# The last layer's second FFN product with tokens on partitions, its norm in the layers' block, and matmuls of zeros in the last unit

## The diff under test

In the last layer the second FFN product has its operands exchanged: the hidden tile (hd) is the stationary operand and w2 the moving one, so the result has tokens on partitions. Three matmuls ahead of it put the state and the bias b2 into the same accumulation. Tile 0's result lies in a bank of the projections, tile 1's in one of the scores. Statistics, root, centring, scaling with the residual, and the store come into the block of the layers; those of tile 0 stand in the last body among the work of unit 11, and the block of the last norm is gone. In unit 11, TensorE also multiplies zeros (128x128 by 128x512, bf16): two matmuls ahead of the centring, one ahead of the variance, four ahead of the gates, two ahead of the second product. The core of the diff:

```diff
@@ -106,10 +106,8 @@
             build_mixer(nc, mixer, sb, sem, bank, first, zeros_b, ones_mean, eps_col, xt, xs, wts, loaded, x, w_in_t, first_in,
                         w_out_t, consts, w_qk, w_v, w_o, w_1, w_2, q_scale, k_scale, cols_in, rope, mask_in)
         with ExitStack() as layers:
-            build_layers(nc, layers, sb, sem, psum, bank, ident, ones_mean, eps_col, xs, wts, loaded, w_qk, w_v,
+            build_layers(nc, layers, sb, sem, psum, bank, ident, zeros_b, xt, out, ones_mean, eps_col, xs, wts, loaded, w_qk, w_v,
                          w_o, w_1, w_2, split_hi, split_done)
-        with ExitStack() as last:
-            build_last(nc, last, sb, sem, psum, ident, eps_col, xt, xs, out)
 
 
 def qk_columns(k):
@@ -678,6 +682,11 @@
     TR, PJ = turns(BODY_TRANSPOSES), turns(BODY_PROJECTIONS)
     tr_free = {"qk": qk_evac, "p": p_evac, "o": o_evac}
     pj_free = {"qk": roped, "v": v_evac}
+
+
+
+    def y(t):
+        return (proj_bank[PJ["v", UNITS - 1, 1][0]] if t == 0 else score_bank[0])[:, 0:P]
 
     def shifted(state, t):
 
@@ -771,6 +780,10 @@
             sync.wait_ge(sc_mm[1], n + 1)
             w1_piece(layer + 1, 1)
             w2_piece(layer + 1)
+        for t in range(TILES):
+            sync.wait_ge(y_out, t + 1)
+            sync.dma_start(out[0, t * P:(t + 1) * P, :], res[:, t, :]).then_inc(stored, 16)
+        sync.wait_ge(stored, 16 * TILES)
 
     @block.gpsimd
     def _(pool):
@@ -837,6 +850,33 @@
 
     @block.tensor
     def _(pe):
+
+
+        def keep_busy(n, count):
+            if n == UNITS - 1:
+                for _ in range(count):
+                    nc.tensor.matmul(proj_bank[PJ["v", n, 0][0]], zeros_b[:, 0:P], zeros_b[:, :], start=True, stop=True,
+                                     skip_group_check=True)
+
+
+        def last_out(n):
+            layer, t = n // 2, n % 2
+            pe.wait_ge(loaded["w2"][layer % 2], 16 * (layer // 2 + 1))
+            if t == 0:
+                pe.wait_ge(v_evac[1], UNITS)
+            low, high = slice(0, DH), slice(DH, P)
+            nc.tensor.matmul(y(t)[:, low], xs[:, 2 * layer + 1, t * P:t * P + P], ident[:, low], start=True, stop=False,
+                             skip_group_check=True)
+            nc.tensor.matmul(y(t)[:, high], xs[high, 2 * layer + 1, t * P + 1:t * P + 1 + P], ident[high, high], start=False, stop=False,
+                             skip_group_check=True)
+            nc.tensor.matmul(y(t), cols[:, layer, C_B2:C_B2 + 1].to_broadcast([P, P]), ident[:, :], start=False, stop=False,
+                             skip_group_check=True)
+            keep_busy(n, 2)
+            pe.wait_ge(h_done, n + 1)
+            for c in range(HC):
+                mm = nc.tensor.matmul(y(t), hd[:, c, :], w2[:, layer % 2, c, :], start=False, stop=(c == HC - 1), skip_group_check=True)
+            mm.then_inc(f_mm, 1)
+
         def project_qk(n, k):
 
             layer = n // 2
@@ -956,7 +996,9 @@
             layer = n // 2
             if g == 0:
                 pe.wait_ge(loaded["wo"][layer % 2], 32 * (layer // 2 + 1))
-                if n:
+                if n == UNITS - 1:
+                    pe.wait_ge(h_done, n)
+                elif n:
                     pe.wait_ge(state_ready, n)
             pe.wait_ge(o_evac[g], n + 1)
             for k in range(4 * g, 4 * g + 4):
@@ -967,12 +1009,14 @@
 
 
         def norm_centre(n):
+            keep_busy(n, 2)
             pe.wait_ge(res1, n + 1)
             nc.tensor.matmul(f_bank[:, 0:P], centre[:, :], shifted(2 * (n // 2) + 1, n % 2), start=True, stop=True,
                              skip_group_check=True).then_inc(f_mm, 1)
 
 
         def norm_var(n):
+            keep_busy(n, 1)
             pe.wait_ge(f_act, N_ACT * n + A_SQUARED)
             nc.tensor.matmul(f_bank[:, P:2 * P], ones_mean[:, :], fq[:, :], start=True, stop=True,
                              skip_group_check=True).then_inc(f_mm, 1)
@@ -989,6 +1033,7 @@
             return mm
 
         def ffn_gates(n):
+            keep_busy(n, 4)
             pe.wait_ge(loaded["w1"][n // 2 % 2], 32 * (n // 4 + 1))
             pe.wait_ge(f_norm, n + 1)
             if n % 2 == 0:
@@ -1005,6 +1050,9 @@
 
         def ffn_out(n):
             layer = n // 2
+            if layer == DEPTH - 1:
+                last_out(n)
+                return
             pe.wait_ge(loaded["w2"][layer % 2], 16 * (layer // 2 + 1))
             pe.wait_ge(h_done, n + 1)
             for c in range(HC):
@@ -1151,6 +1199,15 @@
             nc.scalar.activation(fr[:, :], fr[:, :], ACT.Exp, scale=-0.5).then_inc(f_act, 1)
 
 
+        def last_root(n):
+            t = n % 2
+            if n // 2 < DEPTH - 1:
+                return
+            act.wait_ge(y_stats, 2 * t + 2)
+            nc.scalar.activation(rstd_y[:, t:t + 1], mv_y[:, t, 1:2], ACT.Ln, bias=eps_col[:, 0:1]).then_inc(y_root, 1)
+            act.wait_ge(y_root, 2 * t + 1)
+            nc.scalar.activation(rstd_y[:, t:t + 1], rstd_y[:, t:t + 1], ACT.Exp, scale=-0.5).then_inc(y_root, 1)
+
         def gelu_table(n):
             load_table(nc, act, GELU_SET)
 
@@ -1207,6 +1264,8 @@
                 inverse_norms(n, 0)
                 squares(n, 2)
                 evac_v(n, 1)
+            if live(n - 2):
+                last_root(n - 2)
             if live(n - 1):
                 norm_square(n - 1)
             if live(n):
@@ -1320,8 +1379,31 @@
             ins.then_inc(h_done, 1)
 
 
+
+        def last_norm(n):
+            t = n % 2
+            if n // 2 < DEPTH - 1:
+                return
+            dve.wait_ge(f_mm, N_F * n + F_DONE)
+            nc.vector.bn_stats(st_y[:, t, :], y(t)).then_inc(y_stats, 1)
+            dve.wait_ge(y_stats, 2 * t + 1)
+            nc.vector.bn_aggr(mv_y[:, t, :], st_y[:, t, :]).then_inc(y_stats, 1)
+            dve.wait_ge(y_stats, 2 * t + 2)
+            nc.vector.tensor_scalar(res[:, t, :], y(t), mv_y[:, t, 0:1], None, ALU.subtract).then_inc(y_centred, 1)
+
+        def last_sum(n):
+            t = n % 2
+            if n // 2 < DEPTH - 1:
+                return
+            dve.wait_ge(y_centred, t + 1)
+            dve.wait_ge(y_root, 2 * t + 2)
+            nc.vector.scalar_tensor_tensor(out=res[:, t, :], in0=res[:, t, :], scalar=rstd_y[:, t:t + 1], in1=xt[:, t, :],
+                                           op0=ALU.mult, op1=ALU.add).then_inc(y_out, 1)
+
         def residual2(n):
             layer, t = n // 2, n % 2
+            if layer == DEPTH - 1:
+                return
             dve.wait_ge(f_mm, N_F * n + F_DONE)
             for r, at in halves(t):
                 ins = nc.vector.scalar_tensor_tensor(out=xs[r, 2 * layer + 2, at], in0=f_bank[r, 0:P],
@@ -1362,72 +1444,15 @@
                 head_sums(n, 0)
                 rotate(n, 3)
                 head_sums(n, 3)
+            if live(n - 2):
+                last_norm(n - 2)
             if live(n - 1):
                 residual1(n - 1)
+            if live(n - 2):
+                last_sum(n - 2)
             if live(n):
                 rotate(n, 2)
                 head_sums(n, 2)
-
-
-def build_last(nc, ctx, sb, sem, psum, ident, eps_col, xt, xs, out):
-
-    st6 = sb(ctx, "st6_y", [P, TILES, 2, 6])
-    mv = sb(ctx, "mv_y", [P, TILES, 2])
-    rstd = sb(ctx, "rstd_y", [P, TILES])
-    res = sb(ctx, "res", [P, TILES, DIM])
-    y_mm = sem(ctx, "l_y_mm")
-    stats = sem(ctx, "l_stats")
-    rooted = sem(ctx, "l_rooted")
-    scaled = sem(ctx, "l_scaled")
-    added = sem(ctx, "l_added")
-    stored = sem(ctx, "l_stored")
-
-    block = ctx.enter_context(nc.Block())
-
-
-    def y(t):
-        return psum[:, 2 * t:2 * t + 2, 0:DH]
-
-    @block.sync
-    def _(sync):
-        for t in range(TILES):
-            sync.wait_ge(added, t + 1)
-            sync.dma_start(out[0, t * P:(t + 1) * P, :], res[:, t, :]).then_inc(stored, 16)
-
-        sync.wait_ge(stored, 16 * TILES)
-
-    @block.tensor
-    def _(pe):
-        for t in range(TILES):
-            for half in range(2):
-                r = slice(DH * half, DH * half + DH)
-                mm = nc.tensor.matmul(psum[:, 2 * t + half, 0:DH], xs[r, STATES - 1, t * P + half:(t + 1) * P + half],
-                                      ident[r, r], start=True, stop=True)
-            mm.then_inc(y_mm, 1)
-
-    @block.scalar
-    def _(act):
-        for t in range(TILES):
-            act.wait_ge(stats, 3 * t + 3)
-            nc.scalar.activation(rstd[:, t:t + 1], mv[:, t, 1:2], ACT.Ln, bias=eps_col[:, 0:1]).then_inc(rooted, 1)
-            act.wait_ge(rooted, 2 * t + 1)
-            nc.scalar.activation(rstd[:, t:t + 1], rstd[:, t:t + 1], ACT.Exp, scale=-0.5).then_inc(rooted, 1)
-
-    @block.vector
-    def _(dve):
-        for t in range(TILES):
-            dve.wait_ge(y_mm, t + 1)
-            for half in range(2):
-                nc.vector.bn_stats(st6[:, t, half, :], psum[:, 2 * t + half, 0:DH]).then_inc(stats, 1)
-            dve.wait_ge(stats, 3 * t + 2)
```

(15 more changed lines are left out.)

## The computation

```python
def ffn_layer(x, g, bln, W1, b1, W2, b2):
    mu = x.mean(-1, keepdims=True)
    var = ((x - mu) ** 2).mean(-1, keepdims=True)
    xn = (x - mu) / jnp.sqrt(var + 1e-05) * g + bln
    hg = xn @ W1 + b1
    a, gate = jnp.split(hg, 2, -1)
    return a * jax.nn.gelu(gate, approximate=False) @ W2 + b2

for i in range(DEPTH):                       # DEPTH = 6, DIM = 128, DIM_INNER = 341
    x = attn_layer(shift_tokens(x), Wqkv[i], q_scale[i], k_scale[i], Wo[i]) + x
    x = ffn_layer(shift_tokens(x), ln_g[i], ln_b[i], W1[i], b1[i], W2[i], b2[i]) + x
return x

# the whole
x = L0_attn_x                                # (8, 256, 128) float32
x = x + _layernorm(_L0_attn_ref(_layernorm(x), ...))
x = x + _layernorm(_L0_ffn_ref(_layernorm(x), ...))
```

## Where the time went without the edit

| what | value |
|---|---|
| time, median of 3 runs | 280.76 us (280.51 to 280.99) |
| the profiled execution's own time | 282.38 us |
| its span on the slowest core (core 3) | 280.6 us |
| spans of cores 0 to 7 | 274.6, 275.4, 276.2, 280.6, 277.7, 277.0, 279.1, 277.4 us |
| mean granted TensorE clock of cores 0 to 7 | 0.980, 0.973, 0.974, 0.956, 0.978, 0.973, 0.968, 0.961 |
| TensorE matmuls busy, core 3 | 249.1 us (89%) |
| VectorE, ScalarE, GpSimd busy, core 3 | 194.3, 195.3, 149.6 us |

### Its profile

The page is one execution under the profiler, slowest core; times in us unless marked ns, Lnnn a source line. Parts: engine busy times, 40 slices in busy tenths (PEclk is TensorE's granted clock), DMA queues, the critical chain, the costliest instruction groups (busy, mean ns, idle before and its releaser), DMA issues. The chain is left out here.

```text
span 280.6 us, 10544 instructions; the slowest of 8 cores (274.6 to 280.6 us)
## 1 busy us (share of the span) xinstructions
PE 249.1 (89%) x4304; PEld 179.6 (64%) x4304; DVE 194.3 (69%) x394; ACT 195.3 (70%) x403; POOL 149.6 (53%) x171
## 2 busy tenths in 40 slices
PE   8995968999987988989989999899898998996952
PEld 3862235767765675677667676786686667764841
DVE  2797662958947867769689487795895976966124
ACT  3673555588695794797895977968959478686161
POOL 5400784593665655765936757559476372480000
PEclk9999597999999999999999999999999999999576
DMA  6993016527145055143172351511603302003000
GB/s 132 198 309 121 0 44 129 152 59 169 46 104 144 10 137 129 39 106 106 40 171 63 95 145 51 125 34 48 165 3 78 82 2 59 4 2 78 2 0 19
DMA packets 13998, 23.86 MB, mean 85 GB/s; under 512 B 2176, under 2 KB 6144, under 8 KB 13952
## 3 DMA queue, kind: packets, MB, share of 16 engines
q1 hardware_dynamic: 13808, 23.13, 32.6%
q10 hardware_dynamic: 144, 0.07, 0.1%
HBM read 17.47 MB, written 0.13 MB: 63 GB/s over the span
## 5 line engine op out<-in xcount | busy, mean ns | idle before, releaser
L796 POOL TENSOR_TENSOR qk<-qk 128x512 f32<-128x512 f32 x48 | 61.4, 1280 | 35.9 <-DVE qk L1239 35.9
L1239 DVE TENSOR_TENSOR qk<-psum,tab 128x1024 f32<-128x1024 f32 x48 | 58.5, 1219 | 7.0 <-ACT sqr L1083 6.6
L819 POOL TENSOR_TENSOR qk<-qk,rn 128x512 f32<-128x512 f32 x48 | 49.0, 1043 | 9.0 <-ACT rn L1094 7.3
L149 ACT ACT_TABLE_LOAD x30 | 38.5, 1283 | 1.9 <-PEq L1496 1.2
L789 POOL TENSOR_TENSOR wl<-wraw,wh 128x512 fp32r<-128x512 f32 x20 | 25.6, 1281 | 23.7 <-ACT wh L1068 23.7
L1083 ACT ACTIVATE sqr<-psum 128x512 f32<-128x512 f32 x48 | 28.4, 593 | 5.7 <-PE psum L855 3.3
L1140 ACT COPY oT<-psum 128x512 f32<-128x512 f32 x24 | 14.1, 587 | 25.9 <-PE psum L883 25.4
L1246 DVE TENSOR_REDUCE ss<-sqr 128x8 f32<-128x512 f32 x48 | 31.4, 675 | 0.0
L883 PE MATMUL psum<-first,qk 128*128 128x128 f32 x192 | 26.3, 276 | 1.6 <-POOL qk L819 1.4
L872 PE MATMUL psum<-wv,xs 128*64 128x512 f32 x96 | 25.9, 617 | 1.2 <-DVE qk L1239 1.2
L1253 DVE TENSOR_REDUCE mx<-psum 128x8 f32<-128x512 f32 x24 | 16.6, 691 | 14.1 <-PE psum L916 13.8
(11 more groups left out here) (154 smaller groups left out, 483.2 us busy)
## 6 DMA issues: line engine op xcount, KB each, us to landing
wraw<-in_w_qk SPq DMA_DIRECT2D x24, 256.0 KB, 3.9
v_even<-v_odd SPq DMA_DIRECT2D x36, 130.0 KB, 2.4
wv<-in_w_v SPq DMA_DIRECT2D x12, 256.0 KB, 2.9
wo<-in_w_o SPq DMA_DIRECT2D x12, 256.0 KB, 3.8
w<-in_w SPq DMA_DIRECT2D x12, 170.5 KB, 3.2
w<-in_w SPq DMA_DIRECT2D x6, 192.0 KB, 3.6
v_even<-v_odd SPq DMA_DIRECT2D x12, 65.0 KB, 2.1
rope_in<-in_rope SPq DMA_DIRECT2D x1, 256.0 KB, 5.2
```

The source lines that it names most:

```text
L149: act.add_instruction(mybir.InstLoadActFuncSet(name=nc.get_next_instruction_name(), act_func_set_id=table_set, ins=[], outs=[]))
L796: nc.gpsimd.tensor_tensor(c, c, s[:, :, ::-1, :], ALU.add).then_inc(rope_added[k], 1)
L819: nc.gpsimd.tensor_tensor(h, h, w, ALU.mult).then_inc(qk_done[k], 1)
L1239: nc.vector.tensor_tensor(qk[:, k, :, :].rearrange("p w (h d) -> p w h d", d=DH), src, table, ALU.mult).then_inc(roped[k], 1)
```

## Measured

Change in run time: -1.1%.

| what | before | after |
|---|---|---|
| time, median | 280.88 us (4 runs, 280.51 to 282.75) | 277.60 us (4 runs, 276.60 to 278.21) |
| ratio after / before | | 0.9886, 95% interval 0.9841 to 0.9931 |
| the profiled execution's own time | 282.38 us | 277.0 us |
| span of its slowest core | 280.6 us (core 3) | 274.9 us (core 0) |
| end of the last product to end of the last add, eight cores | 4.13 to 4.16 us, two cores 4.39 and 4.40 | 1.56 to 1.57 us |

The kernel is faster by 3.3 us by the medians and by 3.2 us (1.1%) by the ratio. The forecast of 277.4 us was 0.2 us off the median of this first comparison. The profiled execution of the kernel before was a slow one (282.38 us), and it is a single one, so lengths of steps are read from it, while its longest span and its count of cores at half clock may stand higher than usual.

The account below looks back on a forecast made before the run. No engine is full where the change acts; the kernel's end is one chain. Removing 1.52 and another 1.1 us there (sum 2.6) plus 0.7 us through the clock gives about 3.3 us less: 277.4 us, range 276.1 to 278.7.

Parts of the forecast that it names:

- The write, the change of block and the turning: Between the last unit's second product and the statistics: the norm reads the product's bank, so 1.52 us go.
- Scaling and adding: Behind the last Exp: 1.41 us of scaling and adding both tiles shrinks to one 0.29 us add, about 1.1 us less.
- The three matmuls of state and bias with two of zeros: Ahead of the last unit's second product: estimated 1.0 us at full clock, just fitting in TensorE's 1.05 us of idleness.
- The zeros and the clock: Last unit's first product: zeros keep full clock; 1.1 us counted where a core fell, 0.7 us taken overall.
- the forecast's 1.1: Last unit's first product at full clock: 1.1 us counted of the 1.3 us between 2.90 and 1.60 us.
- The rival: Last unit stays at half clock despite zeros, overrun takes back 1.5 us, scores and attention double: 281.5 us; slower 0.02.

## Review

### Why the prediction was right, and where one of its terms missed

The forecast was 277.4 us. Measured were 277.6 us (4 runs) and, in a second comparison, 278.05 us (6 runs), both within the range of 276.1 to 278.7. Below, a span is a core's time from its first to its last instruction, the mean span its average over the eight cores and all executions, the longest span that of the slowest core, and ± the standard error over executions (39 of the kernel before, 10 of the changed one).

**The main cause.** The kernel ends in a chain that every core goes through alone, from the last product to the last add. It took 4.14 us on most cores (4.39 and 4.40 on two, at half clock in the turning) and takes 1.56 us on all eight: 2.58 us less. Leaving this chain as it was and changing only the clock (the zeros alone) gave 1.0 us of mean time; leaving the zeros out and changing the chain gave 3.5 us (280.70 to 277.24). The chain is most of the gain.

**The write, the change of block and the turning, forecast at 1.52 us.** The norm's statistics began 1.56 us after the product's end and begin 0.03 us after it now, so 1.53 us went. On the profiled slowest core it was the two writes of the state (0.75 us from the product's end to theirs), 0.33 us to the first matmul of the next block and 0.48 us of turning to the statistics. With the product's layout put back inside one block the chain was 3.17 to 3.44 us. The layout by itself is thus worth 1.6 us on a core that keeps full clock in the turning, and up to 1.9 us on one that is granted 0.64 there. The turning in that form (0.80 us for a tile at full clock) is dearer than the form before, so that the change of block saved and this cost about cancel. Crossing the block cost 0.28 us more than a semaphore within it (0.33 against 0.05 us).

**Scaling and adding, forecast at 1.1 us.** The forecast kept 1.17 us from the statistics' start to the end of the Exp and one add of 0.29 us behind it. The first became 1.08 us; the second became a multiply-and-add of 0.35 us with 0.10 us of waiting ahead of it, so the 1.41 us behind the Exp fell by 0.96 rather than 1.1 us. From the statistics' start to the last add's end the chain went from 2.58 to 1.53 us, 1.05 us. With tile 0's norm moved back beside tile 1's it grew by 0.81 us, so tile 0's place is the larger part. The other 0.24 us are what is left of 1.05: the subtraction now runs beside the Ln and Exp, where before it came behind the Exp, in one instruction of 0.41 us with the scaling.

**Nothing of it was pushed elsewhere on the path.** Tile 0's norm, 0.9 us of VectorE with its statistics, centring and the pause between, ran in time in which VectorE waited for the out projection, 1.78 us of which are still left. The store still lands 1.9 to 2.0 us after the last add. The three matmuls of state and bias with two of zeros held nothing back (the product began 0.06 us after the hidden tile, with and without the zeros), but they took longer than the 1.0 us estimated: 1.4 us by the profile's modelled ends (269.17 to 270.54 us). From the out projection to the gates it is 3.30 us with and without the zeros.

**The zeros and the clock, forecast at 0.7 us: the mechanism held, the worth for the time did not show.** At half clock (granted 0.50, 1.2 GHz) the first product's matmuls took 2.90 us, at full clock (2.4 GHz) 1.57. TensorE was busy for only 0.72 us of the 2 us before a fall. In profiled executions without zeros 16 of 24 cores fell in the last unit's FFN (5 of 8 in the kernel before, 4 and 7 of 8 in the changed kernel without zeros), and with zeros none of 40. Over all executions the mean granted clock rose from 0.972 to 0.979 when the zeros alone were added, and dropped from 0.986 to 0.978 when they alone were taken out. The Trainium skill, "TensorE: Matmul & The Clock Gate", section "What's actually happening", describes a clock gate with two states to be seen, 1.2 and 2.4 GHz, set by how busy the engine has been of late. This case's trace agrees: the product took 1.57 us on cores granted 1.00 and 2.90 on cores granted 0.50. A core that fell for the first product alone lost 1.0 us from the gates' start to the second product's end (4.85 against 3.86 in the kernel before, 4.79 against 3.80 in the changed kernel without zeros), close to the forecast's 1.1, and up to 1.7 where it stayed at half longer.

The step that failed is the one from there to the time. The forecast counted 0.7 us of it on the slowest core. Taking the zeros out of the changed kernel cost 0.38 ± 0.18 us in the mean span, 0.1 ± 0.4 in the longest span, and nothing in the time, which was 0.4 ± 0.35 us lower. On the kernel before, the same zeros alone brought 1.0 ± 0.3 us. Two things stand behind the difference. First, the slowest core is chosen by what happens at other places too, which the zeros don't touch. The spans and granted clocks of two cores in one profiled execution of the changed kernel, with zeros on both:

```profile
core 2: 276.1 us, clock 0.975
core 3: 271.1 us, clock 0.994
```

Compared at the same instructions, core 2 was 0.6 us behind core 3 at 41 us and 1.6 us behind at 50 us, after its clock had been at half from about 44 us on. The next large step is not one of the clock. It is a pause of TensorE in the middle of the attention's matmuls, for which the profile shows no releaser ("issue"), on core 2 and then at the same place on core 3:

```profile
111.25 0.24 PE L983 MATMUL psum<-v_even,pT 64*32 64x65 f32 x2 [1.94 <-issue]
```

```profile
107.35 0.24 PE L983 MATMUL psum<-v_even,pT 64*32 64x65 f32 x2 [0.30 <-issue]
```

It took core 2 from 2.3 to 3.9 us behind, and right after it its clock fell, which took it to 5.3 us (stretch, its length, busy time and number of instructions of TensorE matmul, weight load, VectorE, ScalarE and GpSimd, the granted clock, DMA):

```profile
112.00:116.00 4.00, 4.00 (x21) 3.71 (x20) 3.47 (x5) 2.49 (x6) 1.27 (x3) 0.57 0.01 4
```

Such pauses stand near 49, 89, 110 and 222 us in every kernel here, and vary from core to core. Counting those over 0.8 us, the slowest core of each of the eight profiled executions lost 2.8 to 5.0 us in them, the fastest at most 1.9. Their cause is not shown. Second, the time less the longest span was 1.86 ± 0.03 us before, 1.91 ± 0.03 in the changed kernel without zeros and 2.48 ± 0.23 with them; so about 0.6 us of what the spans gained is not in the time. The zeros by themselves don't explain it: on the kernel before they gave 2.06 ± 0.12, and with zeros and the product's layout put back it was 1.83 ± 0.02. It was largest with zeros and the new layout, but tile 0's norm back beside tile 1's, 2.89 ± 0.17. So it shows where zeros and the new layout stand together. What this time outside the spans is, the traces don't show, and it stays open.

The mean span leaves a gap as well. In the profiled executions the stretch from the gates' start to the second product's end took 4.65 us on average over 16 cores without the zeros and 3.80 with them, 0.85 us more, and the mean span over all executions differs by only 0.38 ± 0.18. Either the executions without zeros were shorter ahead of this stretch by chance, or something there gave time back; this is open too.

**Why the total still fitted.** The longest span fell by 3.7 us (278.85 to 275.19), more than the 3.3 forecast, and the 0.6 us outside the spans took it back to 3.0. Of the 3.6 us by which the mean span fell, 2.6 are the chain. From the gates to the second product the profiled cores of before took 4.55 us on average and take 3.80 now, so about 0.75 are the clock of the last unit, as far as one profiled execution of the kernel before tells. The remaining 0.25 us lie elsewhere and were not taken apart. The forecast's closeness rests partly on these offsetting.

**The rival.** The way to slower wanted the clock to stay at half despite the zeros and 1.5 us of overrun. In the five profiled executions with zeros no core was at half in the last unit's first product. Zeros and early matmuls delayed nothing that can be seen: 3.80 us from the gates to the second product's end with them, and 3.80 without the zeros on cores at full clock. The overrun that this rival feared does exist at half clock. With the zeros left out, six of 16 cores were still at half behind the first product, and there the three matmuls for state and bias alone pushed the second product to 0.42 to 0.55 us behind the hidden tile, against 0.06.

### What to carry to other kernels

At the end of this kernel there was nothing to overlap with, so every step between the last product and the store counted in full on every core. Where a kernel ends like that, choose the operands of the last product so that its result lies as the norm and the store want it, add residual and bias in the same accumulation while its other operand is still being made, and do the other tiles' share in the waits before. Read such a gain as the length of that chain on each core; in the changed kernel it is the same to 0.01 us on every core, while the time of the slowest of eight varies by 2 us. A chain with matmuls in it also moves with the clock (3.17 us at full clock, 3.44 at a granted 0.64, with the layout put back). Matmuls of zeros in idle time held the clock in a thin stretch here, but a clock gain on some cores is not a gain of the slowest core: take them out of the finished kernel once and see. Here the changed kernel without them was no slower.

### What the runs showed of the hardware

- Equal activity, unequal clock: two cores with TensorE busy for 0.72 us of the same 2 us were then granted 0.53 and 1.00. What decides it is not in these rows. Spans of the same program in one execution differ by 5 us (271.1 to 276.1 in one of the changed kernel, 270.2 to 275.4 in one without zeros).
- Nine matmuls of 128x128 by 128x512 of zeros in bf16, stood in waits of 0.4 to 1.3 us, and with them no core of 40 fell in that stretch; without them 16 of 24 did. They cost the chain nothing (3.30 us from the out projection to the gates with and without).
- A change of block cost 0.33 us from VectorE's last write to the first dependent matmul, against 0.05 us over a semaphore within a block. The two cores whose last chain was 0.25 us longer lost it in the turning, whose matmuls took 1.12 us there at a granted clock of 0.50, against 0.66 at full clock.
- Statistics over 128x128 in one instruction took 0.30 us; over two halves of 128x64, 0.37 us.
- The reported time exceeded the longest span by 1.7 to 2.6 us in 39 executions of the kernel before and by 1.8 to 3.9 us in ten of the changed one, with nothing in the traces that accounts for it.
- TensorE pauses of 0.8 to 2.2 us with no releaser in the profile stood in the middle of the attention's matmuls near 49, 89 and 110 us, or in a later transpose near 222 us, on 60 of 64 profiled cores. Behind one of 1.94 us, on a core of the changed kernel, the clock fell to half; behind one of the same length, on a core of the kernel without zeros, it stayed full.
